# Two mixture-of-experts layers: second choices chained behind first ones in two tile lists, with some tiles made of two halves

## Chip, cores and metric

One core of a Trainium2 chip runs one program. The metric is the device time in microseconds of one execution, as the median of several runs.

## What is computed

The input is 128 graphs of 64 nodes with 128 features. Four residual layers follow: a graph layer with eigenvectors, a gated mixture of experts, a graph layer with batch norms, and a second mixture of experts with a shared expert. Only the two mixtures are touched here. In both, each of the 8192 tokens goes to two of eight experts and the two results are added with their gates.

```
x = x + _L0_gnn_ref(_layernorm(x), adj, ...)
x = x + _L0_ffn_ref(_layernorm(x), router_w, w1, w2, w3)
x = x + _L1_gnn_ref(_layernorm(x), adj, ...)
x = x + _L1_ffn_ref(_layernorm(x), Wr, W1s, b1s, W2s, b2s, W1p, b1p, W2p, b2p)

_L0_ffn_ref:  topk_probs, topk_idx = top_k(softmax(flat @ router_w.T), 2)
              h = silu(flat @ w1[e]) * (flat @ w3[e])          # 341 wide
              out = sum over the two experts of gate * (h @ w2[e])
_L1_ffn_ref:  shared = gelu(x @ W1s + b1s) @ W2s + b2s
              topw, topi = top_k(softmax(x @ Wr), 2)
              h = gelu(x @ W1p[e] + b1p[e])                    # 512 wide
              out = shared + sum over the two experts of gate * (h @ W2p[e] + b2p[e])
```

## The kernel before

**Routing.** While the graph layer ahead of a mixture still runs, DVE chooses each token's two experts and the place of the token in each expert's list, and GpSimd (POOL) writes the normalised row of each token, with its number and its first gate, to the DRAM tensor `rows` by indirect DMA: 64 transfers of 128 rows (`send`, L1016). `table` (L1044 on) then works out where each tile of 256 rows begins and which expert it has. In `experts_pool` POOL sends all rows a second time, as second choices with the second gate: eight transfers at once, then three per tile.

**Experts.** Each mixture works through `NT` = 71 tiles of 256 rows. Every tile belongs to one expert, and its rows are first choices, second choices or both. Engines work in step, one program order per engine:
- SP loads the tile's rows (`experts_sp`, L1443) into one of four buffers `xin`.
- PE (`experts_pe`) transposes two blocks of 128 rows (`turn_in`, L1595), multiplies them with the expert's first weights (`up`: L1607 and L1608 in the first mixture, L1610 in the second), and with its last weights (`down`, L1619). Each of these fp32 matmuls is two passes in the trace. A tile has 12 up passes of 256 columns in the first mixture and 8 in the second, 12 or 16 down passes of 128 columns, and 2 passes to transpose.
- ACT (`experts_act`) applies Silu (L1575, three chunks) or Gelu with a bias (L1579, four chunks). In the first mixture DVE then multiplies each chunk with the other product (L1552).
- DVE (`experts_dve`) copies the expert's weights of the next tile from the big register area into one of two working sets (`weights`, L1504; in the second mixture the bias row too, L1503), copies the transposed rows (`turned`, L1514, after L1509 that picks the real rows), and scales the result by the gate (`finish`, L1526 and L1531).
- POOL writes the 256 result rows to the DRAM tensor `planes` (`give_back`, L1462: two indirect transfers per tile, from a ring of 18 result buffers), first choices to one plane and second choices to the other.

**The order on PE** is, for tile j: all ups, the first down, `turn_in` of tile j+1, the other downs. An up of tile j+1 therefore stands behind the last down of tile j, and a Gelu of tile j+1 waits until tile j's downs are done.

**Leaving a mixture.** The first plane is fetched and added to `X` tile by tile (L1649, L1667) during the expert tiles 54 to 69. The second plane is fetched when all results have landed (`fetch_second`, L1660) and is added by POOL in the first mixture, by DVE in the second, where POOL stores the output (L2021).

## Time and profile before

| | before |
|---|---|
| median of 3 runs | 1320.69 us (1319.14 to 1322.47) |
| profiled execution, its own time | 1323.55 us |
| its span, first to last instruction | 1321.8 us |
| PE busy | 1070.6 us (81%) |
| DVE busy | 901.8 us (68%) |
| POOL busy | 654.1 us (49%) |
| ACT busy | 550.3 us (42%) |
| first mixture, first to last matmul | 445.4 to 749.1 us |
| second mixture, first to last matmul | 1015.2 to 1286.5 us |

The profile has a timeline of single instructions (start, duration, engine, line, what it writes and reads, the idle time before it and what ended that), sums for stretches of time, and groups of like instructions. PEld is the weight load of PE, which runs beside its matmul passes. An instruction's duration on ACT, DVE and PE can overlap the next one's; how fast they follow each other is read from the starts.

### The profile page before, as it was taken

What the parts mean: (1) busy time and instruction counts of PE and PEld (TensorE: products, weight loads), DVE (VectorE), ACT (ScalarE), POOL (GpSimd) and SP (SyncE); (2) the same over time, 40 slices, a digit from 0 to 9 for tenths busy, and PEclk for the clock granted to TensorE, in tenths of its full rate; (3) what the DMA queues carried; (4) which work ended last, traced back from release to release, by engine and by line L of the source; (5) the groups of instructions that cost most, each with busy time, mean ns of one, the idle gap of its engine ahead of it and who ended that gap; (6) DMA issues with size and microseconds to landing.
All of it is one profiled execution on the core that took longest, in us unless ns stands there. A gap on an engine that the chain in (4) does not pass through costs nothing. (4 is left out here: it accounts for less than half of the span.)

```text
span 1321.8 us, 24078 instructions
## 1 busy us (share of the span) xinstructions
PE 1070.6 (81%) x6500; PEld 908.2 (69%) x6500; DVE 901.8 (68%) x3796; ACT 550.3 (42%) x1613; POOL 654.1 (49%) x675
## 2 busy tenths in 40 slices
PE   3555587448884599999999687889999999999990
PEld 3555576336663488888888553367776998999980
DVE  5776679866787566666667596889964555556763
ACT  2556655504552122222222246555543444444440
POOL 2000000014456777777754494005457777777764
PEclk9999999998895699999999988989999999999995
DMA  9997000000011232222244260001112332223537
GB/s 207 426 428 305 2 1 0 1 0 1 30 39 45 71 82 80 81 79 81 77 118 125 79 226 1 16 1 35 36 38 65 87 88 82 85 88 100 146 94 254
DMA packets 59270, 125.58 MB, mean 95 GB/s; under 512 B 13132, under 2 KB 39637, under 8 KB 57600
## 3 DMA queue, kind: packets, MB, share of 16 engines
q0 software_dynamic: 20000, 73.21, 14.7%
q1 hardware_dynamic: 39136, 50.84, 14.3%
q8 instruction: 53, 0.87, 0.3%
q14 instruction: 81, 0.66, 0.2%
HBM read 50.83 MB, written 74.99 MB: 95 GB/s over the span
## 5 line engine op out<-in xcount | busy, mean ns | idle before, releaser
L1462 POOL DMA_INDIRECT planes<-work,goal x284 | 298.1, 1050 | 120.6 <-issue 52.3
L1016 POOL DMA_INDIRECT rows<-pay,slot x256 | 261.4, 1021 | 190.8 <-issue 64.6
L1619 PE MATMUL bank<-pay 128*128 128x128 f32 (+1 forms) x1988 | 273.4, 278 | 0.3 <-DVE pay L1552 0.3
L1619 PEld LDWEIGHTS bank<-pay 128*128 128x128 f32 (+1 forms) x1988 | 260.4, 191 | 11.1 <-DVE pay L1552 1.2
L1579 ACT ACTIVATE pay<-bank,pay 128x256 f32<-128x256 f32 x284 | 125.8, 475 | 146.3 <-PE bank L1610 146.3
L1575 ACT ACTIVATE pay<-bank 128x256 f32<-128x256 f32 (+1 forms) x213 | 81.6, 383 | 243.0 <-PE bank L1608 209.5
L1610 PE MATMUL bank<-pay 128*128 128x256 f32 x568 | 136.2, 383 | 3.9 <-DVE pay L1504 2.6
L1607 PE MATMUL bank<-pay 128*128 128x256 f32 (+1 forms) x426 | 127.9, 382 | 0.6 <-DVE pay L1514 0.6
L195 PE MATMUL bank<-u 63*64 63x2 f32 (+61 forms) x496 | 73.7, 255 | 67.1 <-DVE u L180 66.1
L1608 PE MATMUL bank<-pay 128*128 128x256 f32 (+1 forms) x426 | 127.5, 381 | 0.0
L1552 DVE TENSOR_TENSOR pay<-pay,bank 128x256 f32<-128x256 f32 (+1 forms) x213 | 88.6, 417 | 54.5 <-ACT pay L1575 54.0
L1504 DVE COPY pay<-wreg 128x1066 f32 (+1 forms) x142 | 104.7, 737 | 30.7 <-issue 30.7
L1610 PEld LDWEIGHTS bank<-pay 128*128 128x128 f32 x568 | 103.6, 192 | 15.8 <-DVE pay L1504 4.4
L195 PEld LDWEIGHTS bank<-u 63*64 63x64 f32 (+61 forms) x496 | 64.4, 217 | 72.6 <-DVE u L180 71.3
L1608 PEld LDWEIGHTS bank<-pay 128*128 128x128 f32 (+1 forms) x426 | 76.2, 179 | 16.6
L714 POOL MEMSET work<- 128x868 f32 x1 | 0.8, 821 | 166.5 <-DVE u L350 166.5
L1607 PEld LDWEIGHTS bank<-pay 128*128 128x128 f32 (+1 forms) x426 | 71.0, 180 | 11.1 <-issue 1.0
L1895 ACT ACTIVATE work<-bank,wreg 128x512 f32<-128x512 f32 x64 | 44.0, 687 | 60.7 <-PE bank L1828 60.7
L1514 DVE COPY pay<-bank 128x256 f32<-128x256 f32 x142 | 59.4, 419 | 13.8 <-PE bank L1595 13.7
L1836 PEld LDWEIGHTS bank<-wreg,work 128*128 128x128 f32 x512 | 62.1, 192 | 8.2 <-issue 4.8
L1526 DVE TENSOR_TENSOR pay<-bank,pay 128x256 f32<-128x256 f32 x71 | 30.1, 424 | 54.9 <-PE bank L1619 54.9
L1836 PE MATMUL bank<-wreg,work 128*128 128x128 f32 x512 | 67.1, 279 | 0.0
(416 smaller groups left out, 2014.1 us busy)
## 6 DMA issues: line engine op xcount, KB each, us to landing
rows<-pay POOLq DMA_DIRECT2D x10, 3432.0 KB, 56.0
pay<-rows SPq DMA_DIRECT2D x142, 130.0 KB
u<-planes SPq DMA_DIRECT2D x64, 256.0 KB, 3.0
planes<-work,goal POOLq DMA_INDIRECT x284
wreg<-in_w SPq DMA_DIRECT2D x1, 4264.0 KB, 24.5
wreg<-in_w SPq DMA_DIRECT2D x1, 4112.0 KB, 13.2
X<-in_x SPq DMA_DIRECT2D x2, 2048.0 KB, 20.3
rows<-pay,slot POOLq DMA_INDIRECT x256
```

Of the source, the lines that this page charges most:

```text
L195: T.matmul(out, A[0:rows, col:col + 1].to_broadcast([rows, N]), rhs, start=True, stop=True).then_inc(hp, 1)
L1016: return self.nc.gpsimd.indirect_dma_start(out=xs, out_offset=bass.IndirectOffsetOnAxis(ap=self.t["slot"][:, k, q:q + 1], axis=0), in_=sel ...
L1462: nc.gpsimd.indirect_dma_start(out=planes, out_offset=bass.IndirectOffsetOnAxis(ap=t["goal"][:, j * 2 + h:j * 2 + h + 1], axis=0), in_=t[" ...
L1504: V.tensor_copy(t["wst"][j % 2][:, 0:WB[layer]], W[:, bass.ds(expert * WB[layer], WB[layer])]).then_inc(s("w"), 1)
L1552: V.tensor_tensor(t["hh"][c][0:w, :], t["hs"][c][0:w, :], ps[c][0:w, TS:2 * TS], ALU.mult).then_inc(s("hh"), 1)
L1575: A.activation(t["hs"][c][0:w, :], ps[c][0:w, 0:TS], ACT.Silu).then_inc(s("hs"), 1)
L1579: A.activation(t["hh"][c], ps[c][:, 0:TS], ACT.Gelu, bias=t["wst"][j % 2][:, 2 * CH1 * P + c:2 * CH1 * P + c + 1]).then_inc(s("hh"), 1)
L1607: T.matmul(ps[c][0:n, 0:TS], w[:, a:a + n], x, start=True, stop=True)
L1608: T.matmul(ps[c][0:n, TS:2 * TS], w[:, HID0 + a:HID0 + a + n], x, start=True, stop=True).then_inc(s("up"), 1)
L1610: T.matmul(ps[c][:, 0:TS], w[:, c * P:(c + 1) * P], x, start=True, stop=True).then_inc(s("up"), 1)
L1619: ins = T.matmul(ps[4 + j % 2][:, h * P:(h + 1) * P], t["hh"][c][0:n, h * P:(h + 1) * P], t["wst"][j % 2][0:n, at + c * P:at + (c + 1) * P ...
L1836: ins = T.matmul(ps[4 + 2 * (i % 2)][:, q * P:(q + 1) * P], t["sh"][c][:, q * P:(q + 1) * P], t["WS"][:, (CH1 + c) * P:(CH1 + c + 1) * P], ...
```

## The change

The 71 tiles of a mixture become two lists of 36 (`LIST`): first the tiles of all first choices, then those of all second choices. In each list 25 tiles (`PURE`) are 256 rows of one expert, as before, and 11 are split: two halves of 128 rows, each with an expert and weights of its own. That makes 47 weight sets in a list, and four working sets (`WAYS`) instead of two.

- POOL no longer sends rows a second time. A row now carries the gates of both choices and the place of the token in the second list (`AT_G1`, `AT_G2`, `AT_NEXT`). When a first-list tile is done, its result and the unchanged row (258 numbers, `LONG`) go by indirect DMA to a new DRAM tensor `chained`, at the token's place in the second list. A second-list tile loads those rows, works on them, adds the scaled result to the one that came along, and its sum goes to a single `plane`.
- So SP waits, ahead of tile 36, until every transfer of the first list has landed. Eight indirect transfers of zeros mark the ends of the lists (`blank_ends`).
- The ring is 8 buffers `xin` that hold a tile from its load until its result has landed.
- `weights` on DVE copies the first set of a tile. The second set of a split tile is copied by ACT (`other_weights`), in the tile ahead of it, after that tile's first chunk.
- A split tile has twice the up passes, of 128 columns each, and in the second mixture eight Gelus of 128 columns instead of four of 256, since each half has its own bias.
- The plane that was fetched and added during the tiles 54 to 69 is gone, and one plane is left to be fetched at the end.
- `table` is rewritten for the four kinds of tiles.

```diff
-NT = (2 * TOKENS + E8 * (TS - 1)) // TS
+PURE = -(-(TOKENS - E8 * (TS - 1)) // TS)
+MIXED = (TOKENS + E8 * (P - 1)) // P - 2 * PURE
+MIXED += MIXED % 2
+LIST = PURE + MIXED // 2
+SETS = PURE + MIXED
+NT = 2 * LIST
...
+RING = 8
+WAYS = 4
...
 def experts_sp
     for j in range(NT):
-        if route.split and j == PURE:
-            sp.wait_ge(S("route_sent_second"), 16 * N * sum(SPLIT[:layer + 1]))
...
+        if j == LIST:
+            sp.wait_ge(S("route_blanked"), 16 * E8 * (layer + 1))
+            for r in range(RING):
+                sp.wait_ge(s(f"back{r}"), past(f"back{r}", 32 * uses(r, LIST)))
+        rows, lo, hi = (xs, P, FULL) if j < LIST else (chained, 0, LONG)
+        ats = [sp.value_load(t["first"][n:n + 1, 0:1], ...) for n in sets_of(j)]
+        if j >= RING:
+            sp.wait_ge(s(f"back{j % RING}"), past(f"back{j % RING}", 32 * (j // RING)))
...
-        if EARLY <= j < EARLY + TILES:
-            fetch_early(sp, S, t, planes, layer, j - EARLY)
...
 def experts_act
+    def other_weights(j):
+        n = sets_of(j)[1]
+        expert = act.value_load(t["expert"][n:n + 1, 0:1], min_val=0, max_val=E8 - 1)
+        act.wait_ge(s("down"), past("down", tile_of(n - WAYS) + 1))
+        if layer == 1:
+            act.wait_ge(s("biased"), tile_of(n - WAYS) + 1)
+            A.copy(t["wst"][n % WAYS][:, WB[1]:WST[1]], t["b2p"][:, bass.ds(expert * P, P)])
+        A.copy(t["wst"][n % WAYS][:, 0:WB[layer]], t["W"][:, bass.ds(expert * WB[layer], WB[layer])]).then_inc(s("w2"), 1)
...
-                A.activation(t["hh"][c], ps[c][:, 0:TS], ACT.Gelu, ...)
+                if split(j):
+                    A.activation(t["hh"][c][:, 0:P], ps[c][:, 0:P], ACT.Gelu, bias=bias[0])
+                    A.activation(t["hh"][c][:, P:TS], ps[c][:, P:TS], ACT.Gelu, bias=bias[1]).then_inc(s("hh"), 1)
+                else:
+                    A.activation(t["hh"][c], ps[c][:, 0:TS], ACT.Gelu, bias=bias[0]).then_inc(s("hh"), 1)
+            if c == 0 and j + 1 < NT and split(j + 1):
+                other_weights(j + 1)
...
 def experts_pe
-        if j + 1 < NT:
+        if j + 1 < NT and j + 1 != LIST:
             turn_in(j + 1)
         for c in range(1, n_c):
             down(j, c)
+        if j + 1 == LIST:
+            turn_in(LIST)
```

**ACT in the second mixture.** Before, every tile is four Gelus of 256 columns, one from each of four result banks; the fifth row begins the next tile (`pay` and `work` are memory regions, `tile_up` and `tile_down` are what the instruction waits for):

```order
L1579 ACTIVATE pay<-bank0,pay 128x256 [waits tile_down,tile_up]
L1579 ACTIVATE pay<-bank1,pay 128x256 [waits tile_down,tile_up]
L1579 ACTIVATE pay<-bank2,pay 128x256 [waits tile_down,tile_up]
L1579 ACTIVATE pay<-bank3,pay 128x256 [waits tile_down,tile_up]
L1579 ACTIVATE pay<-bank0,pay 128x256 [waits tile_down,tile_up]
```

Now, where one split tile ends (`bank3`) and the next begins, which a third follows (`ints` is the table of experts, `wreg` holds the weights of all experts):

```order
L1607 ACTIVATE work<-bank3,pay 128x128 [waits tile_down,tile_up]
L1608 ACTIVATE work<-bank3,work 128x128
L1607 ACTIVATE work<-bank0,work 128x128 [waits tile_down,tile_up]
L1608 ACTIVATE work<-bank0,pay 128x128
L1586 TENSOR_LOAD ints
L1586 ISA x2
L1590 ISA [waits tile_biased,tile_down]
L1590 COPY work<-pay 128x128
L1591 ISA
L1591 COPY work<-wreg 128x1028
L1607 ACTIVATE work<-bank1,work 128x128 [waits tile_down,tile_up]
L1608 ACTIVATE work<-bank1,pay 128x128
```

The load of the expert's number and two copies now stand between the first pair of Gelus (`bank0`) and the second (`bank1`), and the Gelus are pairs of 128 columns.

**PE in the first mixture, where the lists meet.** Before, in the middle of the tiles, the two transposes (`consts`) stand between the downs of a tile:

```order
L1619 MATMUL bank4<-pay 128x128 [waits tile_ys,tile_hh]
L1619 MATMUL bank4<-pay 128x128
L1595 MATMUL bank6<-consts,pay 128x128 [waits tile_xt,tile_xin1]
L1595 MATMUL bank6<-consts,pay 128x128
L1619 MATMUL bank4<-pay 128x128 [waits tile_hh]
L1619 MATMUL bank4<-pay 128x128
L1619 MATMUL bank4<-pay 128x128 [waits tile_hh]
L1619 MATMUL bank4<-pay 128x128
L1607 MATMUL bank0<-pay 128x256 [waits tile_hh,tile_xt,tile_w]
```

Now, at the end of tile 35 (split) and the beginning of tile 36:

```order
L1657 MATMUL bank5<-pay,work 128x128 [waits tile_ys,tile_hh]
L1657 MATMUL bank5<-work 128x128
L1657 MATMUL bank5<-pay,work 128x128 [waits tile_hh]
L1657 MATMUL bank5<-work 128x128
L1657 MATMUL bank5<-pay,work 128x128 [waits tile_hh]
L1657 MATMUL bank5<-work 128x128
L1627 MATMUL bank6<-consts,pay 128x128 [waits tile_xt,tile_xin4]
L1627 MATMUL bank6<-consts,pay 128x128
L1643 MATMUL bank0<-work 128x256 [waits tile_hh,tile_xt,tile_w]
```

All downs of tile 35 are ahead of tile 36's transposes, which wait for a load (`tile_xin4`).

## Rows read from the trace of the kernel before

**Rows 1.** Busy us by stretch: PE, PEld, DVE, ACT, POOL; clock, DMA, GB/s.

```profile
600.00:700.00 100.00, 100.00 (x618) 89.19 (x616) 67.06 (x171) 26.81 (x70) 68.99 (x67) 1.00 0.32 93
...
1112.00:1270.00 158.00, 158.00 (x1101) 149.20 (x1101) 100.47 (x265) 75.63 (x172) 122.17 (x118) 1.00 0.37 107
...
445.00:450.00 5.00, 4.04 (x10) 3.04 (x11) 1.74 (x4) 0.38 (x1) 3.78 (x5) 0.50 0.43 120
...
100.00:200.00 100.00, 65.40 (x470) 61.01 (x469) 72.07 (x531) 61.35 (x355) 0.00 (x0) 1.00 0.23 97
```

**Rows 2.** Timeline of one tile, first mixture: start us, duration us, engine, operation.

```profile
456.88 0.60 PE L1607 MATMUL bank<-pay 128*128 128x256 f32 x2
...
457.95 0.39 ACT L1575 ACTIVATE pay<-bank 128x256 f32<-128x256 f32 x1 [2.12 <-PE bank L1608]
...
460.09 0.42 DVE L1552 TENSOR_TENSOR pay<-pay,bank 85x256 f32<-85x256 f32 x1 [0.44 <-ACT pay L1575]
...
460.50 0.41 DVE L1514 COPY pay<-bank 128x256 f32<-128x256 f32 x1
...
461.11 0.60 PE L1607 MATMUL bank<-pay 128*128 128x256 f32 x2
```

**Rows 3.** Timeline of one tile and the next one's beginning, second mixture.

```profile
1122.38 1.89 PE L1610 MATMUL bank<-pay 128*128 128x256 f32 x8
...
1123.01 1.77 ACT L1579 ACTIVATE pay<-bank,pay 128x256 f32<-128x256 f32 x4 [1.96 <-PE bank L1610]
...
1123.89 0.23 DVE L1503 COPY pay<-pay 128x128 f32 x1 [0.43 <-issue]
...
1124.77 1.50 PE L1619 MATMUL bank<-pay 128*128 128x128 f32 x12
...
1126.11 1.89 PE L1610 MATMUL bank<-pay 128*128 128x256 f32 x8
```

**Rows 4.** Groups of instructions: count, then busy us, mean ns, and idle before them.

```profile
L1579 ACT ACTIVATE pay<-bank,pay 128x256 f32<-128x256 f32 x284 | 125.8, 475 | 146.3 <-PE bank L1610 146.3
...
L1895 ACT ACTIVATE work<-bank,wreg 128x512 f32<-128x512 f32 x64 | 44.0, 687 | 60.7 <-PE bank L1828 60.7
...
L1172 ACT ACTIVATE u<-X 128x128 f32<-128x128 f32 x64 | 18.9, 295 | 0.0
...
L1707 ACT COPY work<-bank 128x512 f32<-128x512 f32 x16 | 9.2, 572 | 0.7 <-PE bank L1740 0.6
...
L1610 PE MATMUL bank<-pay 128*128 128x256 f32 x568 | 136.2, 383 | 3.9 <-DVE pay L1504 2.6 <-DVE pay L1514 1.3
...
L1531 DVE TENSOR_TENSOR work<-pay 128x256 f32<-128x256 f32 x71 | 30.3, 426 | 7.3 <-POOLq L1459 5.0
```

**Rows 5.** Timeline of ACT alone, four instructions of one form in a row.

```profile
875.56 1.64 ACT L1903 ACTIVATE pay<-X,norm 128x128 f32<-128x128 f32 x4
```

**Rows 6.** Timeline around both mixtures' ends.

```profile
747.27 1.80 PE L1619 MATMUL bank<-pay 128*128 128x128 f32 x12
...
750.30 0.98 POOL L1462 DMA_INDIRECT planes<-work,goal  x1 [1.85 <-DVE work L1531]
...
753.82 20.06 SPq L1660 DMA_DIRECT2D u<-planes  x15
...
1284.57 1.95 PE L1619 MATMUL bank<-pay 128*128 128x128 f32 x16
...
1291.75 10.16 SPq L1660 DMA_DIRECT2D u<-planes  x16
```

**Rows 7.** Timeline of the first mixture's first tile, and the second tile's first up.

```profile
442.38 11.47 SPq L1443 DMA_DIRECT2D pay<-rows  x5
...
445.35 0.69 PE L1595 MATMUL bank<-consts,pay 128*128 128x128 f32 x2 [11.69 <-DMA pay<-rows]
...
446.65 1.19 PE L1607 MATMUL bank<-pay 128*128 128x256 f32 x2 [0.61 <-DVE pay L1514]
...
452.66 0.60 PE L1607 MATMUL bank<-pay 128*128 128x256 f32 x2
```

More of the change, by code:

```diff
@@ L826 @@
               picked=GROUPS, gates=GROUPS, total=1, limits=1, limit_row=1, first=1)
-SENT = [16 * N if split else 32 * N for split in SPLIT]
+SENT = 16 * N
 def due(s, lag):
@@ L910, in choose @@
         dve.wait_ge(own.sem, n)
-        n = self.ways * E8 * GQ
-        marks, i, e = self.marks(), r["i"][:, 0:n], r["e"][:, 0:n]
-        if not self.split:
-            own.chain(V.tensor_tensor(marks, r["o1"], r["o2"], ALU.add))
+        n = 2 * E8 * GQ
+        marks, i, e = r["o"], r["i"], r["e"]
         n = own.inc(V.tensor_tensor_scan(i, self.K[:, K_RESET:K_RESET + n], marks, 0.0, ALU.mult, ALU.add))
@@ L1020, in all_sent @@
     def all_sent(self, eng):
[L1022 removed]
+        eng.wait_ge(self.s("sent"), SENT * (self.layer + 1))
     def table(self, dve, own):
[L1026 to L1031 removed]
@@ L1058, in table @@
-        own.chain(V.tensor_tensor_scan(end, self.t["ones"][:, 0:n], k, 0.0, ALU.mult, ALU.add))
-        own.chain(V.tensor_tensor(start, end, k, ALU.subtract))
-        own.inc(V.tensor_scalar(m, start, j, None, ALU.is_le))
-        if self.split:
-            own.chain(V.tensor_tensor(start, start, f, ALU.subtract))
-        own.chain(V.tensor_scalar(u, start, -float(TS), j256, ALU.mult, ALU.add))
-        own.chain(V.scalar_tensor_tensor(out=m, in0=end, scalar=j, in1=m, op0=ALU.is_gt, op1=ALU.mult))
@@ L1065, in table, with by_list @@
-        whole = each_part(count[:, n - E8:n])
-        own.inc(V.tensor_tensor(by_part(k), whole, by_part(u), ALU.subtract))
-        own.chain(V.tensor_tensor(by_part(u), by_part(u), base, ALU.add))
-        own.inc(V.tensor_tensor(k, k, m, ALU.mult))
+        V, K, s, tb = self.nc.vector, self.K, self.s, self.t["tb"]
+        count, a, cum = tb["count"], tb["a"], tb["cum"]
+        begin, end, u, m, w = (tb[name] for name in ("begin", "end", "u", "m", "w"))
+        def by_list(ap):
+            return ap.rearrange("p (l e) -> p l e", e=E8)
@@ new lines, in by_kind, with steps @@
+        def by_kind(ap):
+            return ap.rearrange("p (l k e) -> p l k e", l=2, k=2)
+        def steps(ap):
+            return ap.unsqueeze(1).to_broadcast([P, 2 * E8, 32])
+        base, number = K[:, K_BASE:K_BASE + E8], K[:, K_OFF:K_OFF + E8]
+        place, size = K[:, K_FROM:K_FROM + 4 * E8], K[:, K_SIZE:K_SIZE + 4 * E8]
+        again = K[:, K_FIRST:K_FIRST + 2 * E8]
+        cmp = tb["cmp"].rearrange("p (e i) -> p e i", i=32)
+        whole_begin, whole_end = by_kind(begin)[:, :, 0, :], by_kind(end)[:, :, 0, :]
@@ new lines, in table @@
+        half_begin, half_end = by_kind(begin)[:, :, 1, :], by_kind(end)[:, :, 1, :]
+        dve.wait_ge(s("total"), self.past("total", 1))
+        V.tensor_scalar(self.t["ends"], self.total[:, E8:2 * E8], K[:, K_J:K_J + 1], None, ALU.add).then_inc(s("ends"), 1)
+        own.chain(V.tensor_tensor(by_list(count), by_list(self.total), base.unsqueeze(1).to_broadcast([P, 2, E8]), ALU.subtract))
+        own.chain(V.tensor_tensor(cmp, count.unsqueeze(2).to_broadcast([P, 2 * E8, 32]), steps(K[:, K_WHOLE:K_WHOLE + 32]),
+                                  ALU.is_gt))
@@ new lines, in table @@
+        own.chain(V.tensor_tensor(cmp, a.unsqueeze(2).to_broadcast([P, 2 * E8, 32]), steps(K[:, K_HALF:K_HALF + 32]),
+                                  ALU.is_gt))
+        own.chain(V.tensor_reduce(a, cmp, AX.X, ALU.add))
+        own.chain(V.tensor_tensor_scan(w[:, 0:2 * E8], again, a, 0.0, ALU.mult, ALU.add))
+        own.inc(V.tensor_copy(half_end, by_list(w[:, 0:2 * E8])))
+        own.chain(V.tensor_tensor(half_begin, by_list(w[:, 0:2 * E8]), by_list(a), ALU.subtract))
+        own.inc(V.tensor_tensor(m, begin, place, ALU.is_le))
@@ new lines, in table @@
+        own.inc(V.tensor_tensor(w, end, place, ALU.is_gt))
+        own.chain(V.tensor_tensor(u, place, begin, ALU.subtract))
+        own.inc(V.tensor_tensor(m, m, w, ALU.mult))
+        own.chain(V.tensor_tensor(u, u, size, ALU.mult))
+        own.chain(V.scalar_tensor_tensor(out=by_kind(u)[:, :, 1, :], in0=by_list(cum), scalar=float(TS),
+                                         in1=by_kind(u)[:, :, 1, :], op0=ALU.mult, op1=ALU.add))
+        own.inc(V.tensor_tensor(by_kind(w), by_list(count).unsqueeze(2).to_broadcast([P, 2, 2, E8]), by_kind(u), ALU.subtract))
```

447 lines of the change are left out of this document (209 added, 238 removed).

## Prediction

> **What bounds the kernel now.** I read the busy times by stretch first. In the middle of both mixtures PE is busy for the whole of its stretch, 100.00 of 100 us and 158.00 of 158 us, at full clock, while DVE, ACT and POOL rest a good part of it [rows 1]. So the timeline of single tiles comes next. In the first mixture an up begins at 456.88 and the next tile's at 461.11: a tile lasts 4.23 us [rows 2]. In the second it goes from 1122.38 to 1126.11: 3.73 us [rows 3]. There 12 down passes of 128 columns take from 1124.77 to 1126.11, 0.112 us each, though every one has a weight load of its own. An up pass of 256 columns is twice that: the eight ups, the four passes of the first down and the two transposes share 1122.38 to 1124.77, which leaves (2.39 - 6 x 0.112) / 8 = 0.215 us. A tile's time is therefore its passes on PE. What the other engines do costs nothing as long as PE never waits for it. Third, the groups of instructions say what PE waited for: in the second mixture's ups 3.9 us in all, 2.6 of it for DVE's weight copy, which was late because DVE had waited 5.0 us for POOL to give a result buffer back [rows 4]. That is all that a lighter POOL could return. Last, the ends of the mixtures, where PE stands still, show what a round through DRAM takes [rows 6, 7].
>
> **The tiles.** 72 instead of 71 adds one tile in each mixture: 4.23 + 3.73 = 8.0 us. Halving a tile's ups costs PE nothing by the numbers above (two passes at 0.112 for one at 0.215). 22 of the tiles in each mixture are split.
>
> **ACT's copies, second mixture.** Here I expect the largest loss. ACT runs in order, and the other weight set of the next tile is copied between the first chunk's Gelus and the second's. Now PE cannot go on without the Gelus: its last down needs the fourth chunk, and the next tile's first up stands behind that down. The time of such a tile, from its first up on:
> - First up: four passes at 0.112, 0.45. From the end of two ups to the Gelu it is now 1123.01 - 1122.38 - 0.43 = 0.20 [rows 3]. Gelu begins at 0.65.
> - A Gelu with a bias takes 475 ns at 256 columns and 687 at 512, so 0.828 ns a column, and 369 ns at 128 [rows 4]. Such instructions overlap: four of another form with 128 columns fill 1.64 us [rows 5]; one of them takes 482 ns (the mean of the 64 of that line), so they follow at (1.64 - 0.48) / 3 = 0.386, 0.096 less than one takes. Gelus then follow at 0.274, and the first pair ends at 0.65 + 0.274 + 0.369 = 1.29.
> - Loading the expert's number: DVE stands idle 0.43 for the same step [rows 3]. 1.72.
> - The bias row, 128 columns: 295 ns less 0.096 [rows 4]. 1.92.
> - The weights, 1028 columns: 572 ns for 512 [rows 4] and 516 x 0.828 = 427 more, less 0.096: 0.90. 2.83. (DVE does this copy faster, but is not asked to.)
> - Six more Gelus: the last begins at 2.83 + 5 x 0.274 = 4.20 and ends at 4.57. The last down, 0.04 and four passes later, ends at 5.05.
>
> So 5.05 instead of 3.73: 1.32 us lost in each split tile that a split tile follows, ten in each list. The whole tile ahead of them carries a copy beside four Gelus of 256: by the same steps 4.37, 0.64 lost. The last split tile carries none and loses nothing. Twice 10 x 1.32 + 0.64 makes 27.7 us.
>
> **ACT's copies, first mixture.** Silu is not split and DVE multiplies behind it. Silu begins 1.07 after the first up and takes 0.39 [rows 2], then 0.43 for the number, then 1066 columns, 0.94: the second Silu begins at 2.83 and ends at 3.21. DVE multiplies chunk two to 3.66, chunk three to about 4.02 (0.42 each, a little overlapped), copies the transposed rows 0.41 behind [rows 2] and has them 4.45 after the up; PE takes them 0.15 later (in the first tile the copy ended at 446.50 and PE, which had waited for it, began at 446.65 [rows 7]). That is 4.6 instead of 4.23, for 22 tiles: 8.1 us. These two are steps in which an engine that had been idle becomes the one that PE waits for.
>
> **Where the lists meet.** SP's wait for all transfers of list one empties the pipeline: tile 36's load is queued behind it, PE's transposes wait for the load, and all later tiles stand behind them. The end of a mixture is the same chain as far as the next load. In the first, the last down ends at 747.27 + 1.80 = 749.07, POOL's two writes follow DVE's scaling, and SP loads at 753.82, 4.75 later; in the second, with the bias, 1284.57 + 1.95 = 1286.52 to 1291.75, 5.23 [rows 6]. Loading the tile's address comes after SP's wait, 0.43. Load to transpose is 442.38 to 445.35, 2.97, and transpose to first up 1.30 [rows 7]. The clock then is low, since PE has stood still: it was granted half in 445 to 450 [rows 1], and the first tile took 452.66 - 446.65 = 6.01 [rows 7], 1.78 more than another. Less 0.33 for transposes and the step to the next pass, which a tile has anyway: 10.9 us in the first mixture, 11.4 in the second. That a row is now twice as long is not in it; POOL prepares one descriptor list for 128 rows either way, and I leave up to 2 us for it in the range.
>
> By the Trainium skill (DMA: Bandwidth & Descriptors, section Latency and other measured facts) loading such a number takes about 600 ns at least. The trace shows 0.43 around it. With 0.17 more at 44 copies and two meetings the sum below would be some 8 us higher; the sum goes by the row.
>
> **What goes or is hidden.** The 64 second sends of each mixture leave POOL, and with them DVE's wait: 2.6 us back in the second mixture. The early plane's fetch and its 16 additions lay beside a PE that did not wait, so nothing comes back. The eight zero transfers follow the last send on POOL, which has landed when the first load is issued at 442.38; at about a microsecond and an issue each they are done within some 10 us, when tile 0's result appears (the next tile begins at 452.66 [rows 7]). `table` has about as many instructions as before and is done beside POOL's sends. The last plane's fetch, the additions and the store are as they were.
>
> **Sum.** First mixture: 4.23 + 8.1 + 10.9 = 23.2. Second: 3.73 + 27.7 + 11.4 - 2.6 = 40.2. Together 63.4 us. The profiled execution would go from 1323.55 to 1387 (its span from 1321.8 to 1385); it lies 2.9 above the median of the runs, so the median goes from 1320.7 to **1384 us**.
>
> **Rivals.**
> - *The copies are hidden* after all, and only tiles and meetings cost: 1320.7 + 63.4 - 27.7 - 8.1 = 1348. For it: ACT rests more than half of the time [rows 1]. Against it: that rest lies where PE does downs, and the copy is not put there.
> - *ACT is slower than I take it*: Gelus of 128 columns follow at 0.386, as those four do, which read two operand columns and not one [rows 5]. 0.112 x 8 x 20 = 18 us more: 1402.
> - *The clock falls in the split tiles* of the second mixture, since PE then rests over a microsecond in each. At half clock its 34 passes need 7.6 us, 2.5 more than 5.05, in 20 tiles: 1434. Against it: between 100 and 200 us PE was busy 65 of 100 us, in bursts, and kept the full clock [rows 1].
> - *Weight loads show.* If a pass could not begin before its own load, each of the 22 x (12 + 8) = 440 added passes would cost up to another 0.112: 49 us, 1433. Rows speak against it: 12 passes with 12 loads went at 0.112 each [rows 3]. The Trainium skill (TensorE: Matmul & The Clock Gate, section Part 3: Packing small matmuls) says that loads overlap running matmuls only when they go to other row groups; the trace does not agree.
> - *Not slower: POOL paced the mixtures.* If POOL's queue, not PE, set the end of each mixture, 54 transfers less in each at 0.98 us [rows 6] would return 53 us twice, and 1384 would become 1278. It decides where POOL is more than some 30 us behind at a mixture's end; there it sits idle for 1.85 us until DVE has the last result [rows 6].
>
> **How the numbers follow.** Forecast 0.72, hidden copies 0.07, slower ACT 0.11, clock 0.04, weight loads 0.02, POOL 0.02, and 0.02 for something else near no change. The unknown costs: split tiles of the second mixture lose 1.0 to 1.9 (-6 to +12), those of the first 0.1 to 0.7 (-6 to +7), a meeting costs 9.5 to 13.5 (-3 to +5); together 1369 to 1408 where they add up, and a little more at either end for copies that are partly hidden and for a slower ACT beside a dear meeting. The range is 1358 to 1414. It leaves out the hidden copies, the clock, the weight loads, POOL and the rest, 0.17. A measurement tells 0.3% (4 us) from no change. Faster 0.02, the same 0.02, slower 0.96: any two of the costs alone pass 4 us.
>
> **What would show it.** In the profile after: split tiles at about 5.0 us in the second mixture and 4.6 in the first, whole ones at 3.73 and 4.23; PE idle before downs with ACT as the releaser; one gap of 9 to 10 us on PE in the middle of each mixture, ended by a load from `chained`, with low clock behind it; DVE's wait for POOL gone. I am wrong in the ACT step if split tiles run at the whole ones' pace, in the meeting if the gap is under 8 or over 13 us, and in the whole if whole tiles no longer take 3.73 and 4.23.

## The result, and the profile after

The changed kernel takes 1386.3 us (median of eight runs, 1384.5 to 1389.8) where the kernel before takes 1321.8: a ratio of 1.049, with an interval of 1.047 to 1.051. The forecast was 1384, inside 1358 to 1414. The profiled execution went from a span of 1321.8 us to one of 1385.5.

The page of the changed kernel: the busy times of the engines, then the groups of PE's passes that waited.

```profile
PE 1101.0 (79%) x6992; PEld 939.8 (68%) x6992; DVE 888.6 (64%) x3771; ACT 608.8 (44%) x1774; POOL 540.2 (39%) x563
...
L1657 PE MATMUL bank<-pay,work 128*128 128x128 f32 (+1 forms) x1022 | 152.3, 280 | 8.1 <-ACT work L1608 5.7
L1657 PE MATMUL bank<-work 128*128 128x128 f32 (+1 forms) x994 | 148.6, 281 | 8.0 <-ACT work L1608 5.8
L1643 PE MATMUL bank<-work,pay 128*128 128x256 f32 (+3 forms) x672 | 148.5, 331 | 1.9 <-DVE work L1521 1.9
...
L1627 PE MATMUL bank<-consts,pay 128*128 128x128 f32 x288 | 56.0, 276 | 28.4 <-DMA pay<-chained 18.0
```

PE is busy for 30 us more, and it waits in two places where it did not wait before. The downs (L1657) stood idle for 16.1 us, 11.5 of it until the second half's Gelu (L1608); the transposes (L1627) waited 18.0 us for a load from `chained`. The 3.9 us that the ups of the second mixture had waited [rows 4] are gone: the 1.9 us of L1643 are the first tiles of the two mixtures.

By stretch, with the columns of [rows 1]: whole tiles of the second mixture, its split tiles, then the first mixture's gap at the meeting and the tile behind it.

```profile
1055.00:1130.00 75.00, 75.00 (x525) 70.87 (x525) 42.22 (x101) 35.41 (x80) 45.69 (x41) 1.00 0.36 108
1137.00:1190.00 53.00, 46.99 (x384) 44.58 (x384) 24.12 (x75) 37.49 (x111) 24.52 (x24) 1.00 0.20 60
...
608.80:618.77 9.97, 0.69 (x3) 0.32 (x3) 0.79 (x2) 0.00 (x0) 1.94 (x2) 0.58 0.23 54
618.77:626.00 7.23, 7.23 (x28) 5.85 (x29) 2.41 (x6) 1.15 (x3) 0.00 (x0) 0.63 0.76 194
```

Whole tiles still run without any pause on PE, as in [rows 1]. Split tiles leave PE idle for 6.0 of 53 us while ACT is busy for 37.5. The clock keeps its full 2.4 GHz there. In the gap and behind it the granted clock is 0.58 and 0.63 of full on the mean: part of each stretch has the lower level, 1.2 GHz.

In the table a tile is counted from its first up to the next one's, as the forecast did, and a mixture from its first up to the end of its last down: 446.65 to 749.06 and 1016.94 to 1286.52 before, 449.97 to 778.27 and 1044.46 to 1348.34 after. The row of the copies is what the 22 tiles that carry one lose, their halves included. The meeting is the gap, what tile 36 takes over a usual tile, and what tile 35 takes over one.

| us | first mixture: forecast | measured | second: forecast | measured |
|---|---|---|---|---|
| one more tile | 4.2 | 4.2 | 3.7 | 3.7 |
| ScalarE's 22 copies | 8.1 | 8.9 | 27.7 | 22.7 |
| where the lists meet | 10.9 | 13.0 | 11.4 | 12.5 |
| waits for GpSimd that are gone | 0 | -0.5 | -2.6 | -3.0 |
| first tile | 0 | 0 | 0 | -1.6 |
| mixture | 23.2 | 25.9 | 40.2 | 34.3 |

Outside the mixtures the forecast had nothing, and the profiled executions differ there by 3.5 us. Together that makes 63.7 us in the spans and 64.6 in the medians, where 63.4 was forecast. That the sum is so much nearer than its terms is luck: five us too many for one set of copies stand against three too few at the meetings, and the 3.5 us outside and the first tile's 1.6 were in no term.

**A split tile of the second mixture**, step by step: the PE passes that begin two tiles and the wait between them, then ACT's work in that tile (four of its eight Gelus left out).

```profile
1162.59 0.39 PE L1643 MATMUL bank<-work 128*128 128x128 f32 x2
...
1165.77 0.49 PE L1657 MATMUL bank<-work 128*128 128x128 f32 x2 [0.57 <-ACT work L1608]
...
1167.35 0.39 PE L1643 MATMUL bank<-work,pay 128*128 128x128 f32 x2
```

```profile
1163.24 0.37 ACT L1607 ACTIVATE work<-bank,work 128x128 f32<-128x128 f32 x1 [1.25 <-PE bank L1643]
1163.50 0.36 ACT L1608 ACTIVATE work<-bank,pay 128x128 f32<-128x128 f32 x1
1163.94 0.30 ACT L1590 COPY work<-pay 128x128 f32 x1
1164.15 1.04 ACT L1591 COPY work<-wreg 128x1028 f32 x1
1165.10 0.36 ACT L1607 ACTIVATE work<-bank,work 128x128 f32<-128x128 f32 x1
...
1166.36 0.39 ACT L1608 ACTIVATE work<-bank,pay 128x128 f32<-128x128 f32 x1
```

The tile lasts 4.76 us where 5.05 was forecast. Gelu begins 0.65 after the first up, as forecast, and the first pair ends at 1.27 (forecast 1.29). Then the steps part: the bias row starts 0.08 us behind the pair, where 0.43 had been set down for loading the expert's number.

**A split tile of the first mixture**: two first ups, then ACT.

```profile
558.08 0.40 PE L1643 MATMUL bank<-work,pay 128*128 128x128 f32 x2
...
562.71 0.40 PE L1643 MATMUL bank<-work 128*128 128x128 f32 x2
```

```profile
559.18 0.39 ACT L1601 ACTIVATE work<-bank 128x256 f32<-128x256 f32 x1 [2.34 <-PE bank L1646]
559.85 1.08 ACT L1591 COPY pay<-wreg 128x1066 f32 x1 [0.28 <-issue]
560.83 0.64 ACT L1601 ACTIVATE work<-bank 128x256 f32<-128x256 f32 x2
```

It lasts 4.63 (4.62 on the mean of twenty), forecast 4.6: Silu at 1.10 after the first up, the second one at 2.75. Behind that Silu come DVE's last two products, PE's next downs and DVE's copy of the transposed rows:

```profile
561.24 0.75 DVE L1569 TENSOR_TENSOR work<-work,bank 128x256 f32<-128x256 f32 x2 [1.16 <-ACT work L1601]
...
561.72 0.49 PE L1657 MATMUL bank<-pay,work 128*128 128x128 f32 x2
...
561.98 0.41 DVE L1521 COPY work<-bank 128x256 f32<-128x256 f32 x1
```

PE had begun its two transposes at 561.20 and could have gone on at 561.42. It begins the second chunk's downs at 561.72, when the first of these products is done: 0.30 us late.

**The meeting in the first mixture**: the last down of tile 35, SyncE's load of tile 36, its transposes and its first up.

```profile
608.32 0.39 PE L1657 MATMUL bank<-work 85*128 85x128 f32 x2
...
611.30 0.97 POOL L1489 DMA_INDIRECT chained<-pay,goal  x1 [0.30 <-issue]
614.39 10.11 SPq L1469 DMA_DIRECT2D pay<-chained  x8
...
617.46 0.69 PE L1627 MATMUL bank<-consts,pay 128*128 128x128 f32 x2 [8.76 <-DMA pay<-chained]
...
618.77 1.19 PE L1643 MATMUL bank<-work 128*128 128x256 f32 x2 [0.62 <-issue]
```

From the end of the last down, 608.71, to the load it takes 5.68 us (forecast 5.18), from load to transposes 3.07 (2.97), to the first up 1.31 (1.30): a gap of 10.06. In the second mixture the gap is 10.60. Tile 36 then took 6.93 and 5.59 us instead of 4.23 and 3.73.

### The profile page after: what moved, and what is told of

It is laid out like the page before. It is cut to its first block, busy times and chain, and to the rows that moved or that the text cites. A ratio compares the mean times of both kernels' runs of the same rounds, so it can differ in the third digit from the quotient of the medians.

```text
span 1385.5 us, 25168 instructions
## 1 busy us (share of the span) xinstructions
PE 1101.0 (79%) x6992; PEld 939.8 (68%) x6992; DVE 888.6 (64%) x3771; ACT 608.8 (44%) x1774; POOL 540.2 (39%) x563
## 4 chain that ended last, share of the span: by engine, by line
PE 57%; DVE 18%; issue 14%; ACT 5%; DMA 3%; POOL 2%; DVEq 0%; SPq 0%; ACTq 0%; POOLq 0%
PE bank L1657 16%; PE bank L1643 12%; PE bank L1646 5%; PE bank L195 4%; PE bank L1854 4%; PE bank L1862 4%; PE bank L1813 2%; PE bank L1627 2%; DMA u<-plane 2%; DVE work L1569 1%; PE bank L865 1%; DVE u L180 1%; DVE bnh L1710 1%; DVE u L171 1%; DVE u L166 1%
## 5 line engine op out<-in xcount | busy, mean ns | idle before, releaser
L1004 POOL DMA_INDIRECT rows<-pay,slot x128 | 126.2, 986 | 153.9 <-DVE pay L972 38.5
L1657 PE MATMUL bank<-pay,work 128*128 128x128 f32 (+1 forms) x1022 | 152.3, 280 | 8.1 <-ACT work L1608 5.7
L1657 PE MATMUL bank<-work 128*128 128x128 f32 (+1 forms) x994 | 148.6, 281 | 8.0 <-ACT work L1608 5.8
L1489 POOL DMA_INDIRECT plane<-pay x100 | 102.9, 1029 | 123.7 <-DVE pay L1546 104.6
L1643 PE MATMUL bank<-work,pay 128*128 128x256 f32 (+3 forms) x672 | 148.5, 331 | 1.9 <-DVE work L1521 1.9
L1489 POOL DMA_INDIRECT chained<-pay x100 | 110.6, 1106 | 98.1 <-DVE pay L1542 79.0
L1657 PEld LDWEIGHTS bank<-pay,work 128*128 128x128 f32 (+1 forms) x1022 | 136.2, 191 | 17.2 <-ACT work L1608 8.1
L1643 PE MATMUL bank<-work 128*128 128x256 f32 (+3 forms) x644 | 146.5, 338 | 1.2 <-issue 1.2
L1657 PEld LDWEIGHTS bank<-work 128*128 128x128 f32 (+1 forms) x994 | 133.1, 191 | 17.3 <-ACT work L1608 8.2
L1643 PEld LDWEIGHTS bank<-work,pay 128*128 128x128 f32 (+1 forms) x672 | 106.0, 187 | 10.1 <-DVE pay L1510 1.4
L1643 PEld LDWEIGHTS bank<-work 128*128 128x128 f32 (+1 forms) x644 | 103.6, 189 | 10.0 <-issue 2.1
L1627 PE MATMUL bank<-consts,pay 128*128 128x128 f32 x288 | 56.0, 276 | 28.4 <-DMA pay<-chained 18.0
L1646 PE MATMUL bank<-work,pay 128*128 128x256 f32 (+3 forms) x288 | 72.0, 332 | 0.0
L1646 PE MATMUL bank<-work 128*128 128x256 f32 (+3 forms) x276 | 70.2, 337 | 0.0
## 6 DMA issues: line engine op xcount, KB each, us to landing
wreg<-in_w SPq DMA_DIRECT2D x1, 4264.0 KB, 25.9
```

What stands on the lines that cost most here:

```text
L1004: return self.nc.gpsimd.indirect_dma_start(out=xs, out_offset=bass.IndirectOffsetOnAxis(ap=self.t["slot"][:, q:q + 1], axis=0), in_=self.t ...
L1489: nc.gpsimd.indirect_dma_start(out=out, out_offset=bass.IndirectOffsetOnAxis(ap=goal, axis=0), in_=t["xin"][j % RING][:, h, 0:width], in_o ...
L1627: ins = T.transpose(ps[6][:, h * P:(h + 1) * P], t["xin"][j % RING][:, h, P:2 * P], t["ident"])
L1643: ins = T.matmul(ps[c][0:n, to], w[:, a:a + n], x[:, to], start=True, stop=True)
L1646: ins = T.matmul(ps[c][0:n, to3], w[:, HID0 + a:HID0 + a + n], x[:, to], start=True, stop=True)
L1657: ins = T.matmul(ps[4 + j % 2][:, h * P:(h + 1) * P], t["hh"][c][0:n, h * P:(h + 1) * P], w[0:n, at + c * P:at + (c + 1) * P], start=(c == ...
```

## The experiments

All times are medians. The kernel before took 1321.4 to 1322.5 us beside them on the same chips. Of an edit the main lines are shown; remarks behind # are this text's.

**One weight set.** Do the copies cost, or the halves?

```
-            if c == 0 and j + 1 < NT and split(j + 1):
-                other_weights(j + 1)
...
-            w = t["wst"][set_no % WAYS]
+            w = t["wst"][sets_of(j)[0] % WAYS]
...
```

> Left out: ScalarE copies no second weight set; both halves of a split tile take the first set, so half of each split tile is computed with the wrong expert. The halved passes and the eight half Gelus stay. Theory (the copies on ScalarE are what split tiles lose, 0.39 us in 22 tiles of the first mixture and 1.04 in 20 and 0.92 in two of the second): split tiles run at 4.23 and 3.73 us, 8.9 + 22.7 us go, 1386 becomes 1355. Rival (the halving costs: more passes, weight loads and half Gelus): split tiles stay at 4.62 and 4.77 us and the time at 1386; a share between the two shows as a tile time between.

Measured: 1355.8 us. Split tiles take 4.29 us in the first mixture and 3.79 in the second. One split tile of the second mixture, with first ups as 16 passes in one row, and the next tile's:

```profile
1127.96 1.95 PE L1637 MATMUL bank<-work,pay 128*128 128x128 f32 x16
...
1131.75 1.95 PE L1637 MATMUL bank<-work 128*128 128x128 f32 x16
```

So the copies are 30.5 us of the loss and the halves 0.06 us a tile, 2.6 us for 44. In the second mixture eight passes become sixteen, each with a weight load of its own, for 0.06 us. That is the end of the rival by which weight loads show. The sentence of the Trainium skill that was set beside it (TensorE: Matmul & The Clock Gate, section Part 3: Packing small matmuls), that a load overlaps running matmuls only in another row group, does not hold for these passes: here the trace goes against it.

**The copy ahead of the tile's activations.** Is it the copy or its place?

```
     for j in range(NT):
+        ahead = j + 1 < NT and split(j + 1)
+        if ahead:
+            expert = other_weights(j + 1)      # number, wait, weights
         for c in range(n_c):
...
+        if ahead:
+            other_bias(j + 1, expert)          # bias row, second mixture
...
```

> The same copies at another place: ScalarE copies the other set before the tile's first activation, with the expert's number loaded ahead, and the bias row behind the tile's last Gelu. Theory (the place costs, since the copy stands between Gelus that TensorE waits for): in the second mixture the copy takes from 0 to 1.05 us after the tile's first up, the first Gelu starts at about 1.0 instead of 0.65, the eighth ends at 3.1 and the last down 0.6 later, 3.73 to 3.85 us a split tile; in the first mixture the copy ends where the first Silu begins, 4.23 to 4.3. The time becomes 1355 to 1358. Rival (the copying itself costs, by ScalarE's and VectorE's reads and writes getting into each other's way, wherever it stands): split tiles stay above 4.4 us in both, 1375 or more. Second rival: ScalarE's wait for the last down of the tile before starts the copy late, 4.0 us a tile in the second mixture, 1361.

Measured: 1365.2 us. Split tiles take 4.02 us in the second mixture (4.77 with the copy among the Gelus), as the second rival had it, and 4.42 in the first (4.62), as none had. What is left shows in the second mixture: the first up of a split tile, ACT's copy, the first pair of Gelus, the first down, the next tile.

```profile
1153.82 0.39 PE L1651 MATMUL bank<-work 128*128 128x128 f32 x2
...
1154.10 1.05 ACT L1588 COPY work<-wreg 128x1028 f32 x1 [0.71 <-PE bank L1665]
...
1155.32 0.36 ACT L1616 ACTIVATE work<-bank,pay 128x128 f32<-128x128 f32 x1
...
1155.73 0.49 PE L1665 MATMUL bank<-work 128*128 128x128 f32 x2
...
1157.83 0.39 PE L1651 MATMUL bank<-work,pay 128*128 128x128 f32 x2
```

The copy starts 0.28 after the first up, since it waits for the last down of the tile before. The first pair of Gelus is done 1.86 after the first up, and the first down begins at 1.91, where the ups alone would let it begin at 1.79 (16 passes at 0.112). The place was most of the loss. The expectation had taken the last Gelu for what PE waits for; it was the first pair, late by the 0.28.

**The copy in two parts.**

```
+        part(n, expert, 0, UPS[layer], "w2")               # ahead of the first activation
...
+        part(n, expert, UPS[layer], WB[layer], "w2d")      # behind the last one
...
```

> ScalarE's copy in two parts: the columns of the ups before the tile's first activation, those of the downs, the bias columns and the bias row behind its last. Theory (what is left with the whole copy ahead of the first activation is the first down waiting for the first pair of Gelus, 1.92 us after the first up where the ups need 1.79): the first part, 512 columns, ends 0.9 us after the first up, the first pair of Gelus at 1.4, the eighth at 3.0; split tiles take 3.79 and 4.29 us, as without any copy; 1356. Rival (ScalarE's copies slow the others by reads and writes in the same memory): split tiles stay at about 4.0 and 4.4, 1364.

Measured: 1363.9 us, 8 above the expectation and where its rival had put it. In the second mixture the expected tile holds to the digit: 3.79 us, as with one weight set. ACT's copies beside the others cost nothing there, so the rival's reason is not it. In the first mixture the tile stays at 4.42. Beside the profile with one weight set the mixtures are 3.7 us longer, 2.9 of it by these tiles, and the first up comes 3.5 us later, which says nothing of the edit (it differs by more among traces with the same code there). A first up in the first mixture, ACT's first part and the first Silu:

```profile
578.38 0.46 PE L1659 MATMUL bank<-work 128*128 128x128 f32 x2
...
578.60 0.76 ACT L1594 COPY work<-wreg 128x682 f32 x1 [0.94 <-PE bank L1675]
579.54 0.38 ACT L1615 ACTIVATE work<-bank 128x256 f32<-128x256 f32 x1 [0.18 <-PE bank L1662]
```

Silu does not wait for the copy: behind it ACT rests 0.18 us until PE's second product (L1662) is there. That product is late because the first up is held: its two passes take 0.46 us in the record where they take 0.39 with one weight set, and they begin 0.26 behind the end of VectorE's copy of the transposed rows, 0.20 with one weight set. Silu begins 1.16 after the first up, 0.07 later than with one weight set, and the products and the transposed rows behind it on VectorE (DVE) are as much later, so that the next first up waits again. A tile of 4.29 has no slack on this round: with one weight set the transposed rows are there 4.09 after the first up and PE takes them 0.20 later. Once late, each tile can hand its 0.13 us to the next. That this is how it goes is argued from these times; what begins it, the copy or something else in the tiles ahead, no run here tells.

**VectorE copies both sets.** Would the engine that is faster at a copy hide it?

```
-        n = sets_of(j)[0]
+        for n in sets_of(j):
+            one_set(n, j)      # number, bias row, weights, as for the first set
...
```

> VectorE copies both weight sets of a split tile, one behind the other, and ScalarE none. Theory (the engine's order decides, not its speed at a copy): VectorE needs 0.69 us for 1028 columns where ScalarE needs 1.04, but has 0.42 for the number, 0.23 for the bias row and 0.69 more in a row that already has the bias sums, the product with the gate, a set and the copy of the transposed rows: second mixture 0.2 + 1.0 + 1.35 + 1.35 + 0.15 + 0.42 + 0.2 = 4.5 to 4.7 us a split tile instead of 4.77, first mixture about 4.4 instead of 4.62: 1374 to 1380. Rival (a faster copy is hidden by itself): 3.8 and 4.3 us, 1356.

Measured: 1367.7 us, better than expected and worse than ACT's two parts. Split tiles take 3.86 to 4.4 us in the second mixture and 4.5 in the first (two of them 5.1 and 4.8). DVE in the first mixture, a product and two copies:

```profile
549.27 0.42 DVE L1547 TENSOR_TENSOR pay<-bank,pay 128x256 f32<-128x256 f32 x1 [0.47 <-PE bank L1660]
550.08 0.72 DVE L1514 COPY pay<-wreg 128x1066 f32 x1 [0.38 <-issue]
550.85 0.72 DVE L1514 COPY work<-wreg 128x1066 f32 x1
```

The first copy has 0.38 us of idle time ahead of it: its number is loaded from the start of the product on, 0.81 earlier, and the product covers 0.42 of that. The number of the second is loaded while the first copy runs, and 0.05 is left. The expectation had charged 0.42 for it, the same mistake as in the forecast.

**The second list loads without waiting.** Is the meeting the wait for DRAM, or the order of PE and DVE around it?

```
-            for r in range(RING):
-                sp.wait_ge(s(f"back{r}"), past(f"back{r}", 32 * uses(r, LIST)))
-        rows, lo, hi = (xs, P, FULL) if j < LIST else (chained, 0, LONG)
+        rows, lo, hi = xs, P, FULL
...
```

> Changed data: the second list loads the first list's rows from rows once more, without waiting for the first list's sends (SyncE's wait for them is gone, and nothing is read that they write), so its results are those of the first list. The order on TensorE and VectorE at tile 36 stays. Theory (SyncE's wait, and the low clock behind it, make the meeting): of the gaps of 10.06 and 10.60 us between the last down of tile 35 and the first up of tile 36 about 1.1 us stays for two transposes, VectorE's copy and the steps between, and tile 36 takes 4.23 and 3.73 instead of 6.93 and 5.59: 1386 - 9.0 - 9.5 - 2.7 - 1.9 = 1363. Rival (the chained order on TensorE and VectorE, which empties the pipeline, costs as much as the wait): the gap stays above 4 us, 1375 or more.

Measured: 1363.1 us. The last down of tile 35 and the first ups of tiles 36 and 37:

```profile
605.75 0.39 PE L1655 MATMUL bank<-work 85*128 85x128 f32 x2
...
607.03 0.67 PE L1641 MATMUL bank<-work 128*128 128x256 f32 x2 [0.67 <-issue]
...
611.33 0.60 PE L1641 MATMUL bank<-work,pay 128*128 128x256 f32 x2
```

The gap is 0.9 us (1.4 in the second mixture) and tile 36 takes 4.30 and 3.80. The chained order leaves gaps of about a microsecond; the rest of the meeting, 23 us for both, is the wait and the clock behind it.

**TensorE kept busy over the gap.** Is tile 36 slow by its clock alone? First with 36 products, then with 18.

```
         if j + 1 == LIST:
+            for _ in range(WARM):
+                T.matmul(ps[7][:, 0:TS], t["ident"], t["xte"][j % 2], start=True, stop=True)
             turn_in(LIST)
```

> TensorE does 36 passes of 256 columns into an unused bank while it waits for tile 36's rows, 7.7 us at 0.215 us each. Theory (tile 36 is slow because of TensorE's clock alone, which fell while it stood still): the granted clock stays 1.00, the gaps stay, tile 36 takes 4.23 and 3.73 us, its two transposes 0.4 instead of 0.7: 2.7 + 1.9 + 0.6 less, 1381. Rival (the engines behind TensorE refill: SiluE and VectorE set tile 36): tile 36 stays at 6.9 and 5.6, 1386. Second rival: the passes reach past the rows' arrival and add what they save.

> As the run with 36 passes, with 18: a matrix product of 256 columns is two passes of 0.215 us in the records, so 36 of them took 15.7 us and reached past the rows' arrival. Theory (tile 36 is slow because of TensorE's clock alone): 18 products take 7.7 us, less than the 8.8 and 9.3 us for which TensorE stood still, so the gaps stay at 10.1 and 10.6 or lose 0.3 (two transposes at full clock); tile 36 takes 4.3 and 3.8 us instead of 6.9 and 5.6; 1386 becomes 1381. Rival: the clock falls in what is left of the gap, or the products delay something else: 1385 or more.

Measured: 1390.8 us with 36 products, 1379.5 with 18. (The engine called SiluE in the first text is ScalarE.) The products of the first of these, then those of the second and the first ups of its tiles 36 and 37, then that stretch by engine (columns as in [rows 1]):

```profile
602.85 15.71 PE L1677 MATMUL bank<-work,consts 128*128 128x256 f32 x72
```

```profile
602.43 7.94 PE L1677 MATMUL bank<-work,consts 128*128 128x256 f32 x36
...
612.33 0.67 PE L1644 MATMUL bank<-work 128*128 128x256 f32 x2 [0.62 <-issue]
...
616.63 0.60 PE L1644 MATMUL bank<-work,pay 128*128 128x256 f32 x2
```

```profile
602.43:616.63 14.20, 12.67 (x67) 10.73 (x65) 3.16 (x7) 1.15 (x3) 1.95 (x2) 1.00 0.37 94
```

The first was mis-sized: a product is two passes, so 36 of them are 72, and the gaps grow to 16.4 us, the second rival of that text. But its tile 36 already took 4.30 and 3.80 us. With 18 the gaps are 9.74 and 10.27, the granted clock is 1.00 from the products to the end of tile 36, that tile takes the same 4.30 and 3.80, and the time falls by 6.9 us, 5.1 of it in the gaps and tiles (5 expected). The other 1.8 are within the spread of its four runs, 1378.5 to 1384.2. What TensorE does over the gap counts for nothing in the result; that it works there at all gives back the slow tile.

**Three mends together**: the two parts, the 18 products, and SyncE's number ahead of its waits.

```
+        ats = [sp.value_load(t["first"][n:n + 1, 0:1], ...) for n in sets_of(j)]
         if j == LIST:
             sp.wait_ge(S("route_blanked"), 16 * E8 * (layer + 1))
...
-        ats = [sp.value_load(t["first"][n:n + 1, 0:1], ...) for n in sets_of(j)]
```

> Three mends together: the copy in two parts, 18 products while TensorE waits for tile 36, and the number of a tile's first row loaded by SyncE ahead of its waits. Theory (the losses stand one behind another, so what each gives back adds): 1356 - 5.2 - 2 x 0.43 = 1350. What is left against the kernel before, 29 us, is the two gaps at 9.9 each, two more tiles at 4.2 and 3.7, and 0.06 us in each of 44 split tiles, less the 3 us that VectorE's wait for GpSimd had cost. Rival (the mends overlap, or uncover the next limit, GpSimd's sends): above 1354.

Measured: 1356.5 us, 29.8 less than the changed kernel, 1.025 times the time of the kernel before (1.023 to 1.028). The gaps fall to 9.18 and 9.82: the number ahead is worth 0.56 and 0.45 us there. Of the six us above the expectation, 5.6 are the first mixture's split tiles (0.13 in 22 tiles, 2.9 us) and the first tiles of both mixtures, 7.06 and 5.49 us here, 6.02 and 3.80 in the profile from which the expectation was made (2.7 us).

**Both losses gone**, one weight set and no wait: the sum of two edits already shown.

> Left out and changed together, as in the two runs that did one each: no second weight set (the halves take the first one), and the second list loads the first list's rows again without waiting. Theory (the two losses are independent and are all that the change costs beside two tiles): 1386.3 - 30.5 - 23.2 = 1332.6, or counted up from before: 1321.8 + 8.0 for the tiles + 44 x 0.06 for halves + 0.9 + 1.4 + 0.2 at the two changes of lists - 3.0 for the wait for GpSimd that is gone = 1332. Rival (one loss hides part of the other, or a third cost is in the change): above 1338, or below 1326.

Measured: 1334.0 us (five runs, 1328.6 to 1334.9), 11.5 above the kernel before. The two losses add; beside them the change costs its two tiles (8.0), the halves (2.6) and little else.

**One more result buffer in the kernel before.** Was its stall in the second mixture GpSimd's?

```
-RING = 18
+RING = 19
```

> The kernel before with 19 result buffers instead of 18, and nothing else. Theory (in its second mixture VectorE waited for GpSimd, 64 second sends behind, to give a buffer back, and TensorE lost 3.0 us by it in tiles 22 to 25): one more buffer lets VectorE go on for one tile's sends more, 2.6 us; tiles 22 to 25 take 3.73 us each but for about 0.5 in all, the mixture 267 us instead of 269.6, the time 1319 against 1321.8. Rival (TensorE waited there for the weights' copy for another reason): the tiles stay at 4.7, 5.7 and 3.8 us and the time does not move.

Measured: 1319.9 us against 1322.5, a ratio of 0.9976 (0.9957 to 0.9996): by the time alone hardly to be told from the kernel before, and the trace says it more plainly. Its second mixture takes 266.60 us from the first up to the end of the last down, 2.98 less. The scaling on DVE, and the whole second mixture by engine (columns as in [rows 1]):

```profile
L1531 DVE TENSOR_TENSOR work<-pay 128x256 f32<-128x256 f32 x71 | 30.3, 427 | 2.4
```

```profile
1018.00:1284.50 266.50, 266.50 (x1844) 251.41 (x1844) 164.32 (x435) 125.77 (x284) 205.14 (x197) 0.99 0.33 97
```

The 5.0 us of waiting for GpSimd [rows 4] are gone, PE has no idle time left in the mixture, and tiles 22 to 25 take 3.73 us like all others but the first and the last.

## Why the prediction was right, point by point

**What bounds the kernel.** Right. Whole tiles kept 4.23 and 3.73 us in every kernel here, and every loss lies where PE was made to wait. The result came from reading each stretch as PE's, while ACT's 44% over the span said nothing about the split tiles.

**The tiles and the halves.** Right: one tile more costs 4.23 and 3.73, and halves, forecast at nothing, 0.06 us a tile (one weight set).

**ACT's copies, second mixture.** The mechanism is right, and the term was too large: 27.7 against 22.7. The step that failed is "Loading the expert's number: DVE stands idle 0.43 for the same step". The 0.43 was not the step but what was left of it. The row of DVE ahead of that idle time is a product, and the copy behind follows 0.85 us after the product's start:

```profile
1123.04 0.43 DVE L1531 TENSOR_TENSOR work<-pay 128x256 f32<-128x256 f32 x1
```

On ACT the load begins with the first Gelu of a pair (its duration in ns, then its start in us):

```profile
L1586 ACTq TENSOR_LOAD <-ints x1: 276/276/276, 1163.2 to 1163.2; - x1
```

The bias row follows 0.70 after that Gelu's start, the pair covers 0.62 of it, and 0.08 was left. It is the same elsewhere: 0.67 from the start of a Silu of 0.39 in the first mixture, and 0.81 and 0.77 on DVE where DVE copies both sets. By the Trainium skill (DMA: Bandwidth & Descriptors, section Latency and other measured facts) such a load takes some 600 ns at least. The trace agrees if the whole step is taken, 0.67 to 0.85 from its beginning to the next instruction; the load's own record is 0.28. What came onto the path was only what the instruction running meanwhile did not cover, and ahead of SyncE's load of tile 36, where none did, the step came in whole: without it the load went out 0.60 earlier (below). The other steps were off by less: Gelus follow at 0.25 where 0.274 was forecast, 0.12 us over five of them; the last Gelu's end to the next first up takes 0.60 where 0.48 was forecast. So 0.41 us too many before that point and 0.12 too few behind it make 5.05 of 4.76. The whole tile ahead of the split ones went the other way: 0.92 lost and not 0.64.

**ACT's copies, first mixture.** Right in size, 4.62 against 4.6, and in its steps as far as the second Silu, which begins 2.75 after the first up where 2.83 was forecast: the number left 0.28 and not 0.43, and the copy takes 0.98 from its start to the Silu behind it where 0.94 was forecast. The last steps were others. The forecast had PE wait for the transposed rows; they are there at 562.39, 0.32 before the next first up. PE waited earlier, at the second chunk's downs, for DVE's product. By the forecast's own numbers that path gives 4.6 as well (3.66 for the product, then 0.04 and eight passes of 0.112), so the time could not tell the two apart. The whole tiles ahead of the split ones lost 0.58 and 0.52 where 0.37 was forecast.

**Where the lists meet.** Right in mechanism and low by 2.1 and 1.1 us. Half a microsecond of each lies between the last down and the load. POOL's second send of a mixture's last tile in the kernel before, and the same send and the load in the run with three mends:

```profile
751.58 0.98 POOL L1462 DMA_INDIRECT planes<-work,goal  x1 [0.30 <-issue]
```

```profile
607.23 0.97 POOL L1491 DMA_INDIRECT chained<-pay,goal  x1 [0.30 <-issue]
...
609.72 0.57 SPq L1471 DMA_DIRECT2D pay<-chained  x1
```

From that send's start to the load it takes 2.24 us before (to 753.82 [rows 6]), 3.09 in the changed kernel, and 2.49 with the number loaded ahead. So the number costs 0.60 there where 0.43 was set down, and 0.25 lies between the end of SyncE's wait and its load, where it now also waits for buffer after buffer. By its records that wait ends 2.1 us after the send's start in all three, so rows of twice the length left no cost that can be seen. In the first mixture the largest part is tile 36, 2.70 over a usual tile where 1.78 was forecast (1.86 in the second). The first tile, from which the forecast had taken this price, ran at 0.71 of the clock on the mean, the stretch from 618.77 on at 0.63:

```profile
446.65:452.66 6.01, 6.01 (x27) 5.04 (x27) 2.38 (x6) 1.15 (x3) 4.79 (x5) 0.71 0.27 78
```

This price is not a fixed one: in the five versions that wait and do nothing in the gap it is 2.2 to 3.0 in the first mixture and 1.5 to 3.1 in the second. The 0.33 for transposes was taken off, but tile 35 without them took 4.47 and 3.74, not less than 4.23 and 3.73.

**What goes.** DVE's wait for GpSimd was forecast at 2.6 and gave back 3.0; the extra buffer shows that it was that wait. A shorter one in the first mixture, worth 0.5 in the tile that begins at 545.61, was not in the forecast and is gone in the changed kernel and with the extra buffer.

**The rivals.** Hidden copies: no, though the copy in two parts shows where they would have been, in the second mixture. A slower ACT: no, Gelus follow faster than forecast. The clock in split tiles: no, it was granted in full between 1137 and 1190. Weight loads: no. A GpSimd that paces the mixtures: no.

**What was not in the sum.** Outside the mixtures the changed kernel's profile is 3.5 us longer, 3.3 of it before the first up. The ten traces of the changed kernel and its variants, whose code there is the same, have that first up between 441.7 and 450.0 us, and the two of the kernel before and its variant at 446.7 and 447.7, so a difference of this size is no sign of the change; what sets it is open. The same holds for the second mixture's first tile: 3.80 us in the changed kernel and one variant, 5.3 to 5.5 in all the others and in the kernel before. The granted clock was 1.00 in the changed kernel's and 0.70 in that of the kernel before. One piece does come with the change: from the second mixture's last down to the end it takes 36.6 to 37.2 us in those ten traces and 35.2 to 35.3 in the other two. The forecast had this part "as they were" and so missed 1.3 to 1.9 us; the profiles of the two kernels hide it, since the stretch between the mixtures is 1.7 shorter in the changed one. No run here tells why.

## What to carry to other kernels

Where one engine is busy all the time, price an edit by the order of the tile and not by idle shares: ACT rested for more than half of a tile, and 1.3 us of new work cost 1.04 because it stood between instructions that PE waits for. The same work moved to both ends of ACT's turn, in two parts, cost nothing in the second mixture and 0.13 us a tile in the first. A wait for all results through DRAM costs its whole round trip, 10 us here, and 1.5 to 3 more for the clock if the matrix engine stands still meanwhile; work without any use on that engine over the gap gives the second part back.

## What the runs showed of the hardware

- A load of a number into a register began with the instruction ahead of it on the same engine, and the next instruction began 0.67 to 0.85 us after that start. Only what the running instruction did not cover was left as idle time: 0.43 behind a product of 0.43, 0.28 behind a Silu of 0.39, 0.08 behind two Gelus, 0.05 behind a copy of 0.72.
- The granted clock, 2.4 GHz ahead of the meeting, was on average 0.58 of full in the ten us of the gap, after PE had stopped, and 0.63 in the first 7 us of work behind it. Products into an unused bank over the gap kept it at full, and tile 36 took 4.30 us instead of 6.93.
- A tile of sixteen up passes of 128 columns with sixteen weight loads took 0.06 us more than one of eight passes of 256 with eight.
- ACT copied 1028 columns in 1.04 us and DVE in 0.69, and neither was slower beside the other's: in the changed kernel's trace DVE's 22 copies beside one of ACT's took 0.69 on the mean, the 50 others 0.69; of 1066 columns ACT's took 1.08 beside one of DVE's (3) and without (19).
